# A 32 x 64 basis made orthonormal in two halves of 32 pivots on VectorE, with the loads of x issued in that stage

**Profiler page.** How to read it: one execution, slowest core, us unless ns; L and a number is a source line. 1 busy time by engine, 2 the same in 40 slices (tenths; PEclk the granted TensorE clock), 3 DMA queues, 4 the chain that set the end, 5 groups by cost and what they waited for, 6 DMA issues and landing times. The chain is left out here.

```text
span 2169.9 us, 38141 instructions
## 1 busy us (share of the span) xinstructions
PE 1755.3 (81%) x12097; PEld 1251.1 (58%) x12097; DVE 1296.5 (60%) x3411; ACT 1062.4 (49%) x3153; POOL 878.0 (40%) x1091
## 2 busy tenths in 40 slices
PE   2258871998419985999968899999999999899977
PEld 1124440887419872656647677777777777555533
DVE  5557773453634537778857666556666666455556
ACT  0015330443114432878944466666666666666643
POOL 0003556455565551434434874423324251622233
PEclk9999775999559995999979999999999999999988
DMA  8310001432312225000003322121212122110001
GB/s 343 137 39 2 19 22 39 115 99 68 112 45 71 67 71 170 21 24 29 27 27 81 80 55 64 35 65 35 69 43 70 44 56 54 51 47 28 26 11 39
DMA packets 155839, 135.76 MB, mean 63 GB/s; under 512 B 88085, under 2 KB 128214, under 8 KB 153494
## 3 DMA queue, kind: packets, MB, share of 16 engines
q1 hardware_dynamic: 144278, 98.03, 16.1%
q0 software_dynamic: 9088, 18.70, 2.7%
q10 hardware_dynamic: 2304, 16.91, 1.9%
HBM read 77.03 MB, written 56.54 MB: 62 GB/s over the span
## 5 line engine op out<-in xcount | busy, mean ns | idle before, releaser
L2671 DVE TENSOR_TENSOR delta_sv<-delta_sv,delta_zp 32x256 f32<-32x256 f32 x384 | 161.2, 420 | 170.5 <-PE delta_zp L2312 164.3
L813 POOL DMA_INDIRECT y<-moe_y,moe_aim x156 | 177.4, 1137 | 159.5 <-DVE moe_y L1306 67.6
L1766 ACT ACTIVATE field_p<-field_sp,field_nm 128x128 f32<-128x128 f32 x512 | 180.3, 411 | 0.8 <-DVE field_nm L1850 0.7
L2584 POOL TENSOR_TENSOR delta_dd<-delta_ll,delta_minus 128x1024 f32<-128x1024 f32 (+1 forms) x9 | 23.7, 2636 | 377.9 <-DMA delta_ll<-lanes 377.8
L2591 POOL TENSOR_TENSOR delta_dd<-delta_dd,delta_prod 128x30 f32<-128x30 f32 (+11 forms) x270 | 154.5, 572 | 21.2
L2589 POOL TENSOR_TENSOR delta_prod<-delta_ll,delta_dd 128x30 f32<-128x30 f32 (+11 forms) x270 | 141.4, 524 | 21.2
L2312 PE MATMUL delta_zp<-delta_sv,delta_ct 128*32 128x128 f32 x1536 | 122.5, 281 | 20.3 <-DVE delta_sv L2671 12.4
L2280 PE MATMUL delta_xp<-delta_la,delta_di 128*128 128x256 f32 x512 | 121.4, 391 | 12.6 <-DMA delta_di<-inverses 6.7
L1766 ACT ACTIVATION_READ_ACCUMULATOR field_p<-field_sp,field_nm 128x1 f32 x512 | 128.4, 251 | 0.0
L2312 PEld LDWEIGHTS delta_zp<-delta_sv,delta_ct 128*32 128x32 f32 x1536 | 70.3, 110 | 85.2 <-DVE delta_sv L2671 50.8
L2280 PEld LDWEIGHTS delta_xp<-delta_la,delta_di 128*128 128x128 f32 x512 | 97.2, 194 | 37.5 <-issue 25.0
(11 more groups left out here) (552 smaller groups left out, 4638.3 us busy)
## 6 DMA issues: line engine op xcount, KB each, us to landing
delta_al<-alpha SPq DMA_DIRECT2D x33, 512.0 KB, 4.3
pairs<-c_none ACTq DMA_DIRECT2D x16, 1032.0 KB, 28.3
moe_xg<-pairs SPq DMA_DIRECT2D x78, 129.0 KB, 2.2
moe_yt<-y SPq DMA_DIRECT2D x16, 512.0 KB, 4.5
w_E<-in_E_dram SPq DMA_DIRECT2D x1, 4624.0 KB, 25.4
w_E<-in_E_dram SPq DMA_DIRECT2D x8, 578.0 KB, 3.9
lanes<-delta_la SPq DMA_DIRECT2D x128, 32.0 KB, 1.7
delta_di<-inverses SPq DMA_DIRECT2D x64, 64.0 KB, 2.4
```

Of the source, the lines that this page charges most:

```text
L813: nc.gpsimd.indirect_dma_start(results, bass.IndirectOffsetOnAxis(ap=aim[:, t % AR, j:j + 1], axis=0), y[:, t % YS, j, :], None).then_inc( ...
L1766: last = nc.scalar.activation(p[:, slot, h, :], s_ps[i][:, k, :], ACT.Exp, bias=nm[:, slot, h:h + 1], accum_out=zs[:, slot, h:h + 1])
L2671: nc.vector.tensor_tensor(sv[rows, two, :], sv[rows, two, :], z_ps[2 * pair // HH][rows, at, :], ALU.subtract).then_inc(s["z_kept"], 1)
```

**Old kernel.**

| what | us |
|---|---|
| time, median of three (lowest, highest) | 2166.31 (2165.87, 2172.72) |
| the profiled execution, span | 2169.9 |
| busy: PE, DVE, ACT, POOL | 1755.3, 1296.5, 1062.4, 878.0 |
| loads of the set `basis` issued, first to last | 0.75 to 5.46 |
| first work on VectorE starts (its first operation takes 1.79) | 7.40 |
| eight loads of x issued from | 131.26 |
| `vm` cleared on VectorE, start and duration | 133.24, 3.69 |
| 15 to 124 us: busy PE, DVE; what the DMA engines moved | 22.88, 63.58; 217 GB/s |

**Task.**

```python
gram = raw.T @ raw                                   # raw is 32 x 64
chol = cholesky(gram + 0.0001 * eye, lower=True)     # 64 x 64
q = raw @ solve_triangular(chol, eye, lower=True).T
signs = sign(sum(q * raw, axis=0)); signs = where(signs == 0, 1, signs)
mtr = q * signs
proj = einsum('bsd,kd->bsk', x, input_basis) * spectral_coeff[:, None, :]
hidden = einsum('bsk,kr->bsr', proj, mtr) * rank_coeff[:, None, :]
...                                                  # retention, experts, attention, delta rule, last layer
```

**Patch.**

`mixing_basis` keeps 32 rows at a time, each half on partitions 0 to 31. The Gram matrix is made as two blocks (rows 0 to 31 with all 64 columns, and the 32 x 32 block of the high rows), and the transposed `raw` stands beside each as 32 more columns. A pivot row is sent to all 32 partitions by `stream_shuffle`; the table `pivots`, a new input, holds -1 below the diagonal and 0 elsewhere. Between the halves one matmul makes what the low rows take from the high ones. Small operations move from VectorE to GpSimd and ScalarE. The eight loads of x are issued by SyncE in this stage behind the set `mixing`, which now holds the small tables of the experts too, and the block that waited for `mixing` goes. `vm` is cleared on GpSimd. The code of the pivots is straight-line, where it was a loop.

```diff
--- before.py
+++ after.py
...
-        a = m.sb("a", [R + K, R])
-        cols = m.sb("cols", [R + K, R])
-        diag = m.sb("diag", [R, 2, R])
...
+        rows = [m.sb("rows_low", [K, R + K]), m.sb("rows_high", [K, R])]
+        rawT = m.sb("rawT", [K, 2, K])
+        bc = m.sb("bc", [K, R + K])
+        over = [m.sb(f"over{i}", [K, K]) for i in range(2)]
...
+        qT = m.sb("qT", [K, 2, K])
...
-        gram, folded, picked, spread, moved, products, sums, gate_rows, gate_bias, roots, emptied, chain, done = (
-            m.sem(s) for s in ("gram", "folded", "picked", "spread", "moved", "products", "sums",
-                               "gate_rows", "gate_bias", "roots", "emptied", "chain", "done"))
-        LINKS = 7
+        gram, folded, gate_rows, gate_bias, scaled_made, cut, inverted, roots, emptied, chain, pool_chain = (
+            m.sem(s) for s in ("gram", "folded", "gate_rows", "gate_bias", "scaled", "cut", "inverted", "roots", "emptied",
+                               "chain", "pool_chain"))
...
             def _(sp):
-                sp.dma_start(a[R:R + K, :], w["raw_dram"]).then_inc(moved, 16)
-
...
-
-                sp.wait_ge(done, 1)
-                sp.dma_start(q0[:], qs[R:R + K, :]).then_inc(moved, 16)
...
             def _(pool):
+                ch = Chain(pool, pool_chain)
+                ch.link(nc.gpsimd.tensor_tensor(bias[:], w["wgb"][:], w["ggb"][:], ALU.add))
+                nc.gpsimd.tensor_copy(brow[:], bias[:].unsqueeze(1).to_broadcast([1, B, NE]))
+                nc.gpsimd.tensor_tensor(gg[:], w["condT"][:].unsqueeze(2).to_broadcast([K, B, NE]),
+                                        w["ggW"][:].unsqueeze(1).to_broadcast([K, B, NE]), ALU.mult).then_inc(gate_rows, 1)
                 nc.gpsimd.memset(c["none"][:], 0.0).then_inc(emptied, 1)
+                nc.gpsimd.memset(c["gball"][:, 0:GB, :], 0.0)
...
             def _(act):
+                nc.scalar.activation(c["wg1"][:], w["wg1"][:], ACT.Identity, scale=w["rms_w"][:])
                 act.wait_ge(emptied, 1)
...
-                act.wait_ge(spread, R // 2 + 1)
-                nc.scalar.activation(qs[:], row_ps[:, 0, :], ACT.Sqrt).then_inc(roots, 1)
+                act.wait_ge(folded, 1)
+                nc.scalar.copy(c["obw"][:], obw_ps[:])
+                act.wait_ge(gate_bias, 1)
+                nc.scalar.copy(c["gball"][:, GB:, :].rearrange("p b e -> p (b e)"), gb_ps[:])
+                act.wait_ge(inverted, 1)
+                nc.scalar.activation(root[:], inv[:], ACT.Sqrt).then_inc(roots, 1)
...
             def _(pe):
-                nc.tensor.matmul(gram_ps[:], w["raw"][:], w["raw"][:], start=True, stop=True).then_inc(gram, 1)
+                nc.tensor.matmul(low_ps[:], w["raw"][:, 0:K], w["raw"][:], start=True, stop=True)
+                nc.tensor.matmul(high_ps[:], w["raw"][:, K:R], w["raw"][:, K:R], start=True, stop=True).then_inc(gram, 1)
...
-                with pe.Fori(0, R // 2 + 1) as turn:
-
-                    pe.wait_ge(picked, turn + 1)
-                    nc.tensor.matmul(row_ps[:].rearrange("p c r -> p (c r)"), w["ones"][0:R, 0:R + K],
-                                     diag[:].rearrange("p c r -> p (c r)"), start=True, stop=True).then_inc(spread, 1)
-                pe.wait_ge(products, 1)
-                nc.tensor.matmul(sum_ps[:], w["ones"][0:K, 0:K], prod[:], start=True, stop=True).then_inc(sums, 1)
+                pe.wait_ge(scaled_made, 1)
+                nc.tensor.matmul(cut_ps[:], rows[0][:, K:R], scaled[:], start=True, stop=True).then_inc(cut, 1)
...
             def _(dve):
                 ch = Chain(dve, chain)
-                nc.vector.tensor_scalar(c["wg1"][:], w["wg1"][:], w["rms_w"][:], None, ALU.mult)
-                ch.link(nc.vector.tensor_tensor(bias[:], w["wgb"][:], w["ggb"][:], ALU.add))
-                nc.vector.tensor_copy(brow[:], bias[:].unsqueeze(1).to_broadcast([1, B, NE]))
-                nc.vector.tensor_tensor(gg[:], w["condT"][:].unsqueeze(2).to_broadcast([K, B, NE]),
-                                        w["ggW"][:].unsqueeze(1).to_broadcast([K, B, NE]), ALU.mult).then_inc(gate_rows, 1)
+                def eliminate(half):
+                    t, width = rows[half], rows[half].shape[1]
+                    for j in range(K):
+                        ch.link(nc.vector.stream_shuffle(bc[:, j:width], t[:, j:width], [j] * K))
+                        ch.link(nc.vector.reciprocal(over[half][:, j:j + 1], bc[:, j:j + 1]))
+                        if j + 1 < K:
+                            ch.link(nc.vector.scalar_tensor_tensor(fac[:], t[:, j:j + 1], over[half][:, j:j + 1], w["pivots"][:, j:j + 1],
+                                                                   ALU.mult, ALU.mult))
+                            ch.link(nc.vector.scalar_tensor_tensor(t[:, j + 1:], bc[:, j + 1:width], fac[:], t[:, j + 1:], ALU.mult, ALU.add))
+                    ch.link(nc.vector.tensor_tensor(own[:, half, :], over[half][:], w["ident"][0:K, 0:K], ALU.mult))
+
+                nc.vector.transpose(rows[0][:, R:], w["raw"][:, 0:K])
+                nc.vector.transpose(rows[1][:, K:], w["raw"][:, K:])
+                nc.vector.transpose(rawT[:].rearrange("p h k -> p (h k)"), w["raw"][:])
...
-                ch.link(nc.vector.scalar_tensor_tensor(a[0:R, :], w["ident"][0:R, 0:R], 1e-4, gram_ps[:], ALU.mult, ALU.add))
-                dve.wait_ge(folded, 1)
-                nc.vector.tensor_copy(c["obw"][:], obw_ps[:])
-                nc.vector.memset(c["gball"][:, 0:GB, :], 0.0)
-                dve.wait_ge(gate_bias, 1)
-                nc.vector.tensor_copy(c["gball"][:, GB:, :].rearrange("p b e -> p (b e)"), gb_ps[:])
-                dve.wait_ge(moved, 16)
-                before = ch.n
-                def eliminate(turn):
-                    col = [bass.ds(turn * 2 + j, 1) for j in range(2)]
-                    nc.vector.tensor_tensor(diag[:], w["ident"][0:R, 0:R].unsqueeze(1).to_broadcast([R, 2, R]),
-                                            a[0:R, bass.ds(turn * 2, 2)].unsqueeze(2).to_broadcast([R, 2, R]), ALU.mult).then_inc(picked, 1)
-                    ch.link(nc.vector.tensor_copy(cols[:, col[0]], a[:, col[0]]))
-                    dve.wait_ge(spread, turn + 1)
-                    ch.link(nc.vector.reciprocal(rp[:], row_ps[:, 0, col[0]]))
-                    nc.vector.tensor_copy(row1[:], row_ps[:, 1, :])
-                    nc.vector.scalar_tensor_tensor(fac[:], cols[:, col[0]], -1.0, rp[:], ALU.mult, ALU.mult)
-                    ch.link(nc.vector.scalar_tensor_tensor(cross[:], row_ps[:, 0, col[1]], -1.0, rp[:], ALU.mult, ALU.mult))
-
-                    nc.vector.scalar_tensor_tensor(row1[:], row_ps[:, 0, :], cross[:], row1[:], ALU.mult, ALU.add)
-                    ch.link(nc.vector.scalar_tensor_tensor(a[:], row_ps[:, 0, :], fac[:], a[:], ALU.mult, ALU.add))
-                    nc.vector.tensor_copy(cols[:, col[1]], a[:, col[1]])
-                    ch.link(nc.vector.reciprocal(rp[:], row1[:, col[1]]))
-                    ch.link(nc.vector.scalar_tensor_tensor(fac[:], cols[:, col[1]], -1.0, rp[:], ALU.mult, ALU.mult))
-                    ch.link(nc.vector.scalar_tensor_tensor(a[:], row1[:], fac[:], a[:], ALU.mult, ALU.add))
-
-                with dve.Fori(0, R // 4) as pair:
-                    ch.turn(pair, 2 * LINKS, before)
-                    for k in range(2):
-                        eliminate(pair * 2 + k)
-                ch.turn(0, 0, before + R // 2 * LINKS)
-
-                nc.vector.tensor_tensor(diag[:, 0, :], w["ident"][0:R, 0:R], cols[0:R, :], ALU.mult).then_inc(picked, 1)
+                nc.vector.scalar_tensor_tensor(rows[1][:, 0:K], w["ident"][0:K, 0:K], 1e-4, high_ps[:], ALU.mult, ALU.add)
+                ch.link(nc.vector.scalar_tensor_tensor(rows[0][:, 0:R], w["ident"][0:K, 0:R], 1e-4, low_ps[:], ALU.mult, ALU.add))
+                eliminate(0)
+                ch.link(nc.vector.tensor_reduce(inv[:, 0:1], own[:, 0, :], AX.X, ALU.add))
+                nc.vector.tensor_scalar(scaled[:], rows[0][:, K:], inv[:, 0:1], None, ALU.mult).then_inc(scaled_made, 1)
+                ch.link(nc.vector.tensor_tensor(prod[:, 0, :], rows[0][:, R:], rawT[:, 0, :], ALU.mult))
+                dve.wait_ge(cut, 1)
+                ch.link(nc.vector.tensor_tensor(rows[1][:], rows[1][:], cut_ps[:], ALU.subtract))
+                eliminate(1)
+                nc.vector.tensor_reduce(inv[:, 1:2], own[:, 1, :], AX.X, ALU.add).then_inc(inverted, 1)
+                ch.link(nc.vector.tensor_tensor(prod[:, 1, :], rows[1][:, K:], rawT[:, 1, :], ALU.mult))
+                ch.link(nc.vector.tensor_reduce(sgn[:], prod[:], AX.X, ALU.add))
+                ch.link(nc.vector.tensor_scalar(sgn[:], sgn[:], 0.0, 2.0, ALU.is_ge, ALU.mult))
...
-                ch.link(nc.vector.reciprocal(qs[:], qs[:]))
-                nc.vector.tensor_tensor(qs[:], qs[:], cols[:], ALU.mult).then_inc(done, 1)
-                dve.wait_ge(moved, 32)
-
```

(71 more changed lines are left out.)

**Forecast.** Up to 137 us one serial VectorE chain, not transfers, was taken to bound the kernel, savings passing straight to the end. Elimination 31, start 2, tail 3.3 and hand-over 4 sum to 40 us: 2166.3 to 2126, range 2110 to 2144.

**After the run.** Change in run time: -2.6%.

The changed kernel takes 2112.74 us (median of four runs, 2110.09 to 2113.89); the kernel before takes 2166.09 us (four runs, 2163.40 to 2172.72). The ratio is 0.9741, with a 95% interval of 0.9724 to 0.9758. That is 53 us less, where 40 were forecast as the likeliest case. The time lies 2.7 us inside the lower end of the forecast range.

A forecast was written before the change was run, and what follows sets the result against it.

The forecast's parts named there:

- the elimination: Basis stage: 64 pivots of four linked VectorE operations replace the TensorE round trip; 81 us against 112, 31 us saved.
- the price of a linked wide operation: In each pivot, shuffle and update at 0.43 us each from start to start; with two 0.19 us operations, 1.24 us.
- a risk of slow fetching: Pivots: shuffles with mask loads, or straight-line code fetched beside transfers, cost 70 us more, kernel 2196; slower given 0.04.
- the hand-over: From basis kept to retention's first projection read: x resident, memset on GpSimd, one barrier less; 4 us saved.
- the last steps: From last update to basis kept: about nine short operations, near 2 us, replace a DMA and two matmuls; 3.3 us saved.
- The start: Before elimination: gate rows and copies leave VectorE, one small load added; elimination begins near 10.3 instead of 12.34, 2 us saved.

**Why the forecast of 40 us was 13 short: one term too small, another of the wrong sign.**

The forecast added up the first stage and held that nothing behind it would change. That frame was right: the first projection of the next stage is read 52.1 us earlier (84.96 for 137.07), and the kernel takes 53.3 us less (2112.74 for 2166.09, ratio 0.9741, 0.9724 to 0.9758). **The main cause of the gain is the elimination of 64 pivots, which fell from 112.2 to 63.6 us.** About two thirds of that (33 us, by subtraction) is the new chain of four VectorE operations, which no longer goes over TensorE; one third (15.2 us, measured on the old chain) is that the code became straight-line.

**The term mis-sized: the price of a linked wide operation.** The forecast took 0.43 us from start to start for both the shuffle and the update, from the old loop, and so 1.24 us a pivot and 31 us saved. Measured were 1.06 us for a pivot of 96 columns, 0.92 for one of 34, 0.97 on average: at full width a shuffle takes 0.28 from start to start and an update 0.35, and the reciprocal and the factor together 0.43 where the forecast had 0.38. The 0.43 of the loop was not the price of the operation alone. With the old elimination merely written out with constant columns, the same 64-wide update took 0.32 us to the next operation and a turn 3.03 us instead of 3.32 and 3.70; the basis was ready 15.2 us earlier and the kernel took 2153.15 us. Of those 15.2 us, 16 pauses at the loop's end of 0.38 us make 6; the other 9 are 0.29 us in every turn, nearly all of it around VectorE operations whose column comes from the loop counter (0.11 us of it behind the last update). The way over TensorE took 1.20 us in the loop and 1.18 written out. That the change removes a loop was plain in the diff; the forecast gave it no price of its own, and named straight-line code only as a risk of slow fetching. Nothing of that risk appeared: the pivots kept their 0.92 to 1.06 us with the DMA engines busy 0.98 of the time.

**The step that failed: the hand-over.** The forecast was 4 us saved by issuing the loads of x early, dropping a separate block that waited for loads, and moving a memset of 3.7 us to GpSimd; from the basis kept to the projection read it took 3.7 us more than before (10.88 for 7.22). Two waits took its place.
- SyncE, the engine that issues the loads, became the last at the barrier between the stages. Its last load went out at 80.12 us, 6 us after the basis at 74.08. The eight loads of x took it 17.3 us to issue in this stage, and 4.05 us when they were issued in the next one. That is not what they cost, though: with the loads of x and the block put back, SyncE was done 5.8 us earlier (74.30) and not 17, since later loads then took it longer, and the projection was read at 82.49 instead of 84.96. With every shuffle doubled, the basis came 16.3 us later and the projection only 10.1. With 34 later loads issued after the barrier instead, the first matmul came 0.8 us after the basis, at 74.88 instead of 81.10. The forecast asked only whether a transfer ends last, not when the issuing engine is free. The wait exists only because the elimination got short: with the old elimination and the new hand-over, the first matmul came 0.8 us after the basis.
- A copy of 8 columns on VectorE took 2.99 us, until GpSimd's memset ended. Moved behind it, it took 0.16 us and the projection was read 1.7 us earlier (83.41 for 85.08 in the changed kernel run beside it). The Trainium skill ("SBUF — State Buffer", section "Who interferes with whom") says that a VectorE copy in a two-port mode and a GpSimd operation exclude each other for a whole instruction; by that rule the memset, moved to run in parallel, holds the copy, and the trace agrees (2.99 us against 0.16), though no row shows the mode in which the copy ran. In the forecast the memset on GpSimd was free.

With the old elimination kept and only the hand-over changed, the kernel took 2166.80 us, 0.9994 of before (0.9978 to 1.0009): that part of the change is worth nothing that the total can show, and 2.5 us at the projection.

**Right:** the last steps (3.3 us forecast, 3.5 measured), in which a DMA and two matmuls went. The start was right in its direction and nearly twice the size (2 us forecast, 3.7 measured): the small operations left VectorE. Neither was tried alone.

**The two errors partly cancelled.** The elimination was worth 17.5 us more than forecast and the hand-over 7.7 us less; with 1.7 us more at the start and 0.2 at the last steps this makes 12 of the 13 us. That these errors had opposite signs is luck: the sum was closer to the result than its largest term was. The last one or two microseconds are within what the unchanged stages vary from run to run (1707 to 1716 us between two fixed points). A version with both waits taken away took 2107.95 us beside 2115.07 for the changed kernel on the same chip.

What was not separated: how much the new chain would lose in the form of a loop; and whether the 0.29 us of a loop turn belong to computing the register address or to another part of handling such an instruction. Only loop against written-out code was tried.

**What to carry to other kernels.**

Price a chain of small operations from rows of code in the same form: a linked operation in a loop with register-computed columns carries time that is not the operation's. When a stage is made shorter, list what else ends at its barrier, the engine that issues the loads included, and ask which of them is last now. Work moved to GpSimd is free only where VectorE does nothing beside it that it can hold up.

**What the runs showed of the hardware that was not expected.**

- Loading the shuffle's mask took 0.01 us, and a linked `stream_shuffle` of 32 partitions 0.28 us from start to start at 96 columns, with 0.24 busy, falling to 0.17 at 33 columns.
- Nearly every load issued by SyncE took 0.43 us between 68.7 and 76 us of the changed kernel, where the DMA engines moved 97 GB/s, and 2.2 us on average (17.28 us for the eight of x) between 26.2 and 43.5 us, where they moved 419 GB/s. Busy transfers alone do not make it slow: from 56.2 to 58.6 us, where the profile shows the DMA engines fully busy, issues took 0.43 us too, and the next one 6.80.
- Beside a GpSimd memset of 3.73 us, a VectorE copy of 128x8 took 2.99 us and ended with it, but VectorE's own memset of 128x512, started 0.2 us after GpSimd's, took 0.48 us, as it did without one beside it.
- A loop turn of twelve small VectorE operations, with columns taken from the loop counter, cost 0.29 us over straight-line code (3.32 for 3.03 us), and 0.38 us more at each return.
